# Attention with three score buffers, one bank of sums, four-block units taken in twos, and a last router stage of two tiles

**Profile.** The page is one execution under the profiler, slowest core; times in us unless marked ns, Lnnn a source line. Parts: engine busy times, 40 slices in busy tenths (PEclk is TensorE's granted clock), DMA queues, the critical chain, the costliest instruction groups (busy, mean ns, idle before and its releaser), DMA issues.

```text
span 259.6 us, 6500 instructions
## 1 busy us (share of the span) xinstructions
PE 217.1 (84%) x2372; PEld 115.7 (45%) x2372; DVE 148.7 (57%) x516; ACT 183.5 (71%) x260; POOL 116.4 (45%) x197
## 2 busy tenths in 40 slices
PE   1494586999999999979999999999998278859970
PEld 0483472333334333314344243344342268869970
DVE  7988987511258841103324957756852657569960
ACT  1669658999999899967997878887987114414520
POOL 8300760557653442424651222626427004856783
PEclk9999789999999999979999999999999858979995
DMA  5400063333000033433579911102001620253332
GB/s 164 112 1 0 15 170 99 91 90 119 0 3 4 0 82 96 102 89 94 165 216 301 333 53 44 34 12 74 13 0 35 139 80 19 47 92 34 30 31 21
DMA packets 23562, 20.15 MB, mean 78 GB/s; under 512 B 3150, under 2 KB 19039, under 8 KB 23524
## 3 DMA queue, kind: packets, MB, share of 16 engines
q1 hardware_dynamic: 20452, 17.12, 24.0%
q0 software_dynamic: 3072, 2.54, 6.3%
HBM read 8.13 MB, written 5.34 MB: 52 GB/s over the span
## 4 chain that ended last, share of the span: by engine, by line
PE 62%; DVE 19%; ACT 6%; issue 5%; DMA 3%; POOL 2%; POOLq 1%; DVEq 0%; ACTq 0%
PE psO L1354 24%; PE psS L1323 15%; PE psS L1447 5%; PE psN L1369 4%; ACT pbuf L657 3%; PE psM L1501 2%; PE psM L1388 2%; PE psN L1501 2%; PE psM L1398 2%; PE psM L1393 2%; PE psS L1212 2%; DVE bst L705 2%; DMA dispatched_last<-h,slot 1%; DVE stack L733 1%; ACT xn L564 1%
## 5 line engine op out<-in xcount | busy, mean ns | idle before, releaser
L657 ACT ACTIVATE pbuf<-psS 128x1024 f32<-128x1024 f32 (+1 forms) x152 | 138.8, 1002 | 15.9 <-PE psS L1323 14.1
L1354 PE MATMUL psO<-pbuf,v 128*9 128x256 f32 (+1 forms) x1408 | 91.6, 345 | 0.8 <-POOL pbuf L515 0.7
L515 POOL TENSOR_SCALAR_AFFINE_SELECT pbuf<-pbuf 128x256 f32<-128x256 f32 x128 | 51.8, 425 | 87.4 <-ACT pbuf L657 87.0
L1323 PE MATMUL psS<-stack 64*128 64x512 bf16 (+3 forms) x384 | 58.1, 334 | 2.9 <-issue 1.8
L1354 PEld LDWEIGHTS psO<-pbuf,v 128*9 128x9 f32 x1408 | 26.2, 89 | 34.2 <-issue 26.2
L1323 PEld LDWEIGHTS psS<-stack 64*128 64x128 bf16 x384 | 15.4, 93 | 53.0 <-ACT pbuf L657 31.4
L542 POOL DMA_INDIRECT out<-ye,back x16 | 24.7, 1544 | 8.8 <-DVE ye L1153 5.0
L960 DVE RECIPROCAL rl<-psN 128x8 f32<-128x8 f32 (+1 forms) x24 | 5.3, 222 | 36.8 <-PE psN L1369 36.7
L677 ACT ACTIVATE qkn<-psS,b1c 128x128 f32<-128x128 f32 x32 | 10.0, 364 | 21.5 <-PE psS L1447 21.4
L949 DVE COPY ots<-psO 128x256 f32<-128x256 f32 (+1 forms) x24 | 12.2, 510 | 21.7 <-PE psO L1354 19.2
L1447 PE MATMUL psS<-xeT,stack 128*128 128x128 f32 x128 | 19.4, 301 | 3.5 <-DVE xeT L1086 3.5
(11 more groups left out here) (194 smaller groups left out, 274.6 us busy)
## 6 DMA issues: line engine op xcount, KB each, us to landing
stack<-parts SPq DMA_DIRECT2D x88, 64.0 KB, 2.1
stack<-in_L_ffn_w SPq DMA_DIRECT2D x16, 256.0 KB, 5.3
dispatched<-zeros SPq DMA_DIRECT2D x8, 132.0 KB, 1.9
dispatched_last<-zeros SPq DMA_DIRECT2D x8, 132.0 KB, 1.9
xe<-dispatched SPq DMA_DIRECT2D x4, 264.0 KB, 4.1
xt<-in_L_attn_x SPq DMA_DIRECT2D x2, 512.0 KB, 4.0
out<-xt SPq DMA_DIRECT2D x4, 256.0 KB, 3.7
stack<-dispatched_last SPq DMA_DIRECT2D x2, 264.0 KB, 3.4
```

The source lines that it names most:

```text
L515: ins = nc.gpsimd.affine_select(out=v, in_=v, compare_op=ALU.is_ge, fill=0.0, base=0, pattern=[[0, 2], [1, P]], channel_multiplier=-1)
L657: nc.scalar.activation(pbuf[n % NPB][:, :, 0:w], psS[n % 2][:, :, 0:w], ACT.Exp).then_inc(s_exp, 1)
L1323: ins = T_.matmul(psS[n % 2][:, g, at:at + w], stack[b][rows, 1, p, j * P:j * P + P], stack[b][rows, 0, p, i0 * P:i0 * P + w], start=True, ...
L1354: ins = T_.matmul(dst, v9[:, b * NT + j, 2 * p + g, :], src[:, a0:a0 + step * (k - 1) + 1:step, :], start=(u == 0), stop=(u == len(units) ...
```

**Starting point.**

| | before |
|---|---|
| time, median of 3 runs (lowest, highest) | 264.47 us (261.63, 264.55) |
| the profiled execution: its time, its span | 261.32 us, 259.6 us |
| TensorE matmul busy | 217.1 us (84%) |
| VectorE, ScalarE, GpSimd busy | 148.7, 183.5, 116.4 us |
| exponentials of units: number, busy, first and last start | 152, 138.8 us, 42.2 and 197.7 us |
| values of units on TensorE: number, busy | 1408, 91.6 us |
| scores of units on TensorE: number, busy | 384, 58.1 us |
| chain that ended last: TensorE, VectorE, ScalarE | 62%, 19%, 6% of the span |

**Reference program.**

```python
h = _layernorm(x) * (1 + ca) + sa                       # ca, sa, ga, ... = silu(c) @ wmod, one row a batch
k, q = _layernorm(k, kln_w, kln_b), _layernorm(q, qln_w, qln_b)     # per head
dot = einsum('bqhs,bkhs->bhqk', q, k) * scale           # causal mask, then softmax
attn = softmax(where(causal, dot, -inf))
x = x + ga * (einsum('bhqk,bkhs->bqhs', attn, v) @ Wo + bo)
h = _layernorm(x) * (1 + cb) + sb
probs = softmax(h @ router_w); gate, idx = max(probs), argmax(probs)
pos = cumsum(one_hot(idx), axis=tokens) - 1             # over all 2048 tokens; kept where pos < capacity
x = x + gb * gate * expert_idx(h)                       # relu(h @ w1 + b1) @ w2 + b2
```

**Change tried.** The units are recut so that all 144 hold four blocks. Batch 1 is cut into three phases: tiles 0 to 3 for two pairs a round (4 rounds of 5 units), tiles 4 and 5 for four pairs a round (2 rounds of 11), tiles 6 and 7 for four pairs a round (2 rounds of 15); 16 rounds in all. There are three score buffers (`psS`) and five exponential buffers, and one bank of sums (`psV`); transposes to tokens go into `psM`, shared with the side steps. TensorE issues two units' scores, four units ahead, and then two units' values. The router has stages of 4, 4, 4, 2 and 2 tiles; two parts of a stage's work on VectorE (`rstd`, `centre`) have places of their own among the units. The zero writes to the experts' tensors come earlier in the queue.

```diff
-    ROUNDS = ([(0, p, ALL_QUERIES, 0, NT) for p in range(NP)]
-              + [(1, p, FIRST_HALF, 0, NT // 2) for p in range(NP)]
-              + [(1, p, SECOND_HALF, NT // 2, NT // 2) for p in range(NP)])
+    def first_tiles(p):
+        return [run(p, 1, 1, 2, 3) + run(p, 3, 3), run(p + 1, 1, 1, 2, 3) + run(p + 1, 3, 3),
+                run(p, 2, 2, 3) + run(p + 1, 2, 2, 3), run(p, 0, 0, 1, 2, 3), run(p + 1, 0, 0, 1, 2, 3)]
+    def two_tiles(p0, i):
+        ones = sum((run(p, i + 1, i + 1) for p in range(p0, p0 + 4)), [])
+        twos = sum((run(p, j, i, i + 1) for p in range(p0, p0 + 4) for j in range(i, -1, -1)), [])
+        return [ones] + [twos[k:k + 4] for k in range(0, len(twos), 4)]
+    ROUNDS = ([(0, whole(p), place_whole) for p in range(NP)]
+              + [(1, first_tiles(p), place_first) for p in range(0, NP, 2)]
+              + [(1, two_tiles(p, 4), place_two) for p in range(0, NP, 4)]
+              + [(1, two_tiles(p, 6), place_two) for p in range(0, NP, 4)])
...
-    STAGES = TT // 4
+    STAGE = [(0, 4), (4, 4), (8, 4), (12, 2), (14, 2)]
...
+    AT = [(76, 0, "turn"), (78, 1, "turn"), (82, 0, "project"), (87, 0, "rstd"), (88, 1, "project"),
+          (92, 0, "centre"), (93, 0, "modulate"), (96, 0, "turn_h"), (97, 1, "rstd"), (98, 0, "logits"),
...
+          (134, 3, "logits"), (136, 3, "counts")]
...
-        psS = [ps("psS0", [P, 2, 512]), ps("psS1", [P, 2, 512])]
-        psO = [ps("psO0", [P, 512]), ps("psO1", [P, 512])]
-        psN = ps("psN", [P, 512])
+        psS = [ps(f"psS{i}", [P, 2, 512]) for i in range(NPS)]
+        psV = ps("psV", [P, 512])
         psM = ps("psM", [P, 512])
+        psN = psS[2][:, 0, :]
+        psO = [psV, psS[2][:, 1, :]]
...
-        NPB = 4
+        NPB = 5
...
             def copy_sums(r):
...
-                V.tensor_copy(ots[:, r % 2, cols], psO[r % 2][:, cols]).then_inc(o_cp, 1)
+                V.tensor_copy(ots[:, r % 2, :], psV[:, :]).then_inc(o_cp, 1)
...
+            for n in range(0, TOTAL, 2):
...
+                for m in (n, n + 1):
+                    if m + 1 in FIRST:
+                        copy_sums(WHERE[m][0])
+                for m in (n, n + 1):
+                    side(m)
+                for m in (n, n + 1):
+                    if m in TOKENS_AT:
+                        divide(TOKENS_AT[m])
...
             def scores(n):
...
-                    pe.wait_ge(s_exp, n - 1)
+                    pe.wait_ge(s_exp, n - NPS + 1)
...
             def values(n):
...
-                    if r >= 2:
-                        pe.wait_ge(o_cp, r - 1)
+                    if r:
+                        pe.wait_ge(o_cp, r)
...
-            def to_tokens(n):
-                pe.wait_ge(o_cp, n + 1)
+            def to_tokens(r, parts, steps):
+                pe.wait_ge(o_cp, r + 1)
+                pe.wait_ge(o_n, r)
+                if steps:
+                    pe.wait_ge(t_v, steps)
+                pe.wait_ge(b_v, parts)
+                for c in range(4):
+                    ins = T_.transpose(psM[:, P * c:P * c + P], ots[:, r % 2, P * c:P * c + P], ident[:, :])
...
             for b in range(B):
                 modulation_rows(b)
-                scores(b)
-            for n in range(-1, TOTAL):
...
-                if 2 <= n + 3 < TOTAL:
-                    scores(n + 3)
...
-                values(n)
+            for n in range(LEAD):
+                scores(n)
+            for n in range(0, TOTAL, 2):
...
+                for m in (n + LEAD, n + LEAD + 1):
+                    if m < TOTAL:
+                        scores(m)
+                for m in (n, n + 1):
+                    values(m)
+                for m in (n, n + 1):
+                    kind, k = SIDE.get(m, (None, 0))
+                    if kind == "parts":
+                        transpose_parts(k, tokens_before(m))
+                    elif kind not in (None, "rows", "bias"):
+                        router(kind, k, tokens_before(m))
+                for m in (n, n + 1):
+                    if m in TOKENS_AT:
+                        to_tokens(TOKENS_AT[m], parts_before(m), steps_before(m))
```

More of the change, by code:

```diff
@@ L57, in adaln_block @@
     STACK_DMAS = [2 * TERMS - ON_POOL, 2 * TERMS]
[L58 to L69, removed]
@@ L70, in adaln_block, with run, whole @@
-    ROUNDS = ([(0, p, ALL_QUERIES, 0, NT) for p in range(NP)]
-              + [(1, p, FIRST_HALF, 0, NT // 2) for p in range(NP)]
-              + [(1, p, SECOND_HALF, NT // 2, NT // 2) for p in range(NP)])
+    def run(p, j, *tiles):
+        return [(p, j, i) for i in tiles]
+    def whole(p):
+        return [run(p, 0, 0, 1, 2, 3), run(p, 0, 4, 5, 6, 7), run(p, 1, 1, 2, 3) + run(p, 3, 3),
+                run(p, 1, 4, 5, 6, 7), run(p, 2, 2, 3) + run(p, 6, 6, 7), run(p, 2, 4, 5, 6, 7),
+                run(p, 3, 4, 5, 6, 7), run(p, 4, 4, 5, 6, 7), run(p, 5, 5, 6, 7) + run(p, 7, 7)]
@@ new lines, in place_whole, with place_first, place_two @@
+    def place_whole(p, i):
+        return STRIP[i], i // 2
+    def place_first(p, i):
+        return STRIP[i], 2 * (p % 2) + i // 2
+    def place_two(p, i):
+        return STRIP[i] ^ (p % 2), p % 4
+    STRIP = [(0, 1, 1, 0)[i % 4] for i in range(NT)]
+    PLACE = [2 * (i // 2) + STRIP[i] for i in range(NT)]
+    assert sorted(PLACE) == list(range(NT))
+    ROUNDS = ([(0, whole(p), place_whole) for p in range(NP)]
+              + [(1, first_tiles(p), place_first) for p in range(0, NP, 2)]
+              + [(1, two_tiles(p, 4), place_two) for p in range(0, NP, 4)]
+              + [(1, two_tiles(p, 6), place_two) for p in range(0, NP, 4)])
@@ L73, in adaln_block @@
     NR = len(ROUNDS)
-    NU = [len(r[2]) for r in ROUNDS]
+    NU = [len(r[1]) for r in ROUNDS]
     FIRST = [sum(NU[:r]) for r in range(NR + 1)]
@@ L95, in adaln_block @@
[L95 to L98, removed]
-    ON_PE = [step for step in ORDER if step[1] != "modulate"]
-    SIDE = {(0, 2): ("rows", 0), (3, 2): ("parts", 0), (3, 6): ("parts", 1), (4, 2): ("parts", 2),
-            (4, 6): ("parts", 3), (5, 2): ("bias", 0), (5, 6): ("bias", 1)}
@@ L104, in adaln_block @@
[L104 to L109, removed]
+    BLOCKS = [ROUNDS[r][1][u] for r, u in WHERE]
+    assert sorted((ROUNDS[r][0],) + k for n, (r, u) in enumerate(WHERE) for k in BLOCKS[n]) == [
+        (b, p, j, i) for b in range(B) for p in range(NP) for j in range(NT) for i in range(j, NT)]
@@ new lines, in adaln_block, with runs @@
+    assert all(len(k) == 4 for k in BLOCKS) and TOTAL % 2 == 0
+    TOKEN_UNIT = 3
+    LEAD, NPS = 4, 3
+    def masked(n):
+        return any(j == i for _, j, i in BLOCKS[n])
+    def runs(blocks, joins):
+        found = []
+        for k in range(len(blocks)):
+            if k and joins(blocks[k - 1], blocks[k]):
+                found[-1][1] += 1
+            else:
+                found.append([k, 1])
+        return found
+    STAGE = [(0, 4), (4, 4), (8, 4), (12, 2), (14, 2)]
+    STAGES = len(STAGE)
@@ new lines, in adaln_block @@
+    STAGE_ROUND = [NP, NP, NP + 4, NP + 6, NP + 8]
+    FILL_UNITS = {n: k for k, n in enumerate((1, 3, 6, 10, 12, 15, 19, 21))}
+    STEPS = ["turn", "project", "modulate", "turn_h", "logits", "counts"]
+    AT = [(76, 0, "turn"), (78, 1, "turn"), (82, 0, "project"), (87, 0, "rstd"), (88, 1, "project"),
+          (92, 0, "centre"), (93, 0, "modulate"), (96, 0, "turn_h"), (97, 1, "rstd"), (98, 0, "logits"),
+          (100, 2, "turn"), (101, 1, "centre"), (102, 0, "counts"), (104, 2, "project"), (105, 1, "modulate"),
+          (108, 1, "turn_h"), (109, 2, "rstd"), (110, 1, "logits"), (112, 1, "counts"), (114, 2, "centre"),
+          (115, 2, "modulate"), (118, 2, "turn_h"), (120, 3, "turn"), (122, 2, "logits"), (124, 3, "project"),
+          (126, 2, "counts"), (127, 3, "rstd"), (128, 3, "centre"), (129, 3, "modulate"), (130, 3, "turn_h"),
+          (134, 3, "logits"), (136, 3, "counts")]
@@ new lines, in adaln_block @@
+    ORDER = [(stage, step) for _, stage, step in AT if step not in ("rstd", "centre")] + [(STAGES - 1, step) for step in STEPS]
+    ON_PE = [step for step in ORDER if step[1] != "modulate"]
+    SIDE = {1: ("rows", 0), 25: ("parts", 0), 28: ("parts", 1), 34: ("parts", 2), 37: ("parts", 3),
+            42: ("bias", 0), 46: ("bias", 1)}
+    for n, stage, step in AT:
+        SIDE[n] = (stage, step)
+    TOKENS_AT = {FIRST[r] + TOKEN_UNIT: r - 1 for r in range(1, NR)}
+    assert B == 2 and NT == 8 and len(set(SIDE)) == len(AT) + 7 and not set(TOKENS_AT) & set(SIDE)
@@ new lines, in adaln_block, with steps_before, parts_before, tokens_before @@
+    ROUTER_EXP = {n + 3: stage for n, stage, step in AT if step == "logits"}
+    SCATTERS = {n: 1 for n in (106, 107, 108, 109, 116, 117, 118, 119, 129, 130, 131, 132, 139, 140)}
+    def steps_before(n):
+        return max([0] + [ORDER.index((stage, step)) + 1 for at, stage, step in AT
+                          if at // 2 <= n // 2 and (stage, step) in ON_PE])
+    def parts_before(n):
```

(220 more changed lines are left out.)

103 lines of the change are left out of this document (38 added, 65 removed).

**Estimate beforehand.** It took ScalarE's exponentials and TensorE together as the bound. First batch minus 3 us, second minus 8, tail minus 4 and modulation rows plus 1 summed to minus 14, from 264.5 to about 250 us, range 242 to 260.

**Outcome.** Run time went up by 8.9%.

The changed kernel takes 285.86 us (median of four, 283.43 to 287.82) against 263.24 us for the kernel before (261.63 to 264.55): 1.0895 of its time, 95% interval 1.0823 to 1.0968. It is slower by 9%, where 250 us were forecast. The changed kernel's own runs lie up to 4 us apart, so differences of a few us are rough.

The account below looks back on a forecast made before the run.

Parts of the forecast that it names:

- First batch minus 3 us: First 72 units: at ScalarE's 0.91 us each they take 65 us against about 69 before, minus 3 us.
- 0.8 us of TensorE a unit, second batch minus 8 us.: Second batch's 72 units: 0.8 us of TensorE each, plus router steps, transposes and bank waits, 78 us against 86.
- 2 us of waits for the single bank: Second batch: waits for the single bank of sums add about 2 us to its forecast 78 us.
- Tail minus 4 us.: Last copy of sums to last scatter's issue, 21 us: two scatters and half of several steps go, minus 4 us.
- The way to the other side: Single bank at 16 round ends and shared bank stop TensorE, some 30 places, 1 us each: 280 us; slower over 2%: 0.09.

**Why the prediction was wrong.**

The main cause of the measured outcome: the change left waits in the order of its work that the engines reach before what they wait for is there, and these cost more than the change saves. Mended in three places (the quads waited for one by one, the router's exponential two units later, VectorE's side steps moved from ahead of the bank's copies), with the recut, the three score buffers, the single bank and the twos all kept, the kernel took 257.8 us instead of 284.2, 0.982 of the kernel before. So neither the single bank nor the third buffer nor the recut has to make it slower; what each is worth by itself no run took apart.

- **"First batch minus 3 us"**, 72 units at ScalarE's pace of 0.91 us. The stretch to the eighth copy of sums grew by 13.7 us instead. 11.4 us are the wait for all four quads ahead of the second batch's first scores; I had read the loop over the quads in the diff without asking when the last transfer lands. Both profiles show it issued at 123 to 124 us, while the units need only the first quad at 114. Waiting quad by quad alone gave 276.4 us, minus 7.9. The rest of the step failed too. ScalarE had waited for scores only 2.0 us in all there before, so faster units on TensorE could win little; and the first 72 exponentials by themselves took 71.6 us from the first's start to the last's, 69.1 before. The longest stop among them is the single bank's, whose copy stood behind the first part of the second batch's queries and keys (timeline of TensorE, then of ScalarE):

```profile
74.43 0.62 PE L1421 MATMUL psV<-pbuf,v 128*9 128x256 f32 x8 [3.24 <-DVE ots L986]
```

```profile
75.41 1.94 ACT L697 ACTIVATE pbuf<-psS 128x1024 f32<-128x1024 f32 x2 [2.75 <-PE psS L1390]
```

- **"0.8 us of TensorE a unit, second batch minus 8 us."** The price held only where TensorE was fed and at its upper clock: 0.77 us a unit, 0.87 before. Over the whole second batch it did not (windows view of scores, then of values, before and after: window; length; TensorE, weight loads; granted clock; DMA):

```profile
114.00:200.40 86.40, 29.76 (x192) 7.90 (x190) 0.98 0.36 105
114.00:200.40 86.40, 48.83 (x732) 13.25 (x732) 0.98 0.36 105
```

```profile
125.40:230.50 105.10, 25.62 (x288) 10.90 (x288) 0.89 0.20 59
125.40:230.50 105.10, 46.74 (x1092) 28.38 (x1092) 0.89 0.20 59
```

The same blocks kept TensorE busy for 78.6 us before and 72.4 after, 1.0 us for each of the 72 units and not 0.8. The granted clock fell from 0.98 to 0.89. The larger fault is that the sum took TensorE alone as the path and ScalarE as always fed. ScalarE stops in its order in front of the router's small exponential, 13.3 us in four stops against 0.9 us in one before. Moving it two units later alone gave 276.6 us, minus 7.6. With pairs, "three units behind" no longer means what it meant with single units: TensorE does two units' values, about 1 us, and then the logits, 1 us, while ScalarE has one or two exponentials in hand. The third buffer does not help there, because it is the reader of the buffers that stands.
- **"2 us of waits for the single bank"** in the second batch. It was mis-sized: 6.0 us there, 9.7 us in all units, 4.2 us the longest. Each copy takes 0.69 us; the waits are long where VectorE has a chain of steps in front of it. Moving those steps, with the last stages' scatters behind them, gave minus 4.9 us alone (279.3 us) and minus 9.0 on top of the other two edits.
- **"Tail minus 4 us."** The direction was right, the size half: from the last copy to the end 59.2 us became 51.2. To the last scatter's issue, the stretch that the sum was about, 21.0 us became 15.4. The other 2.4 us were not in the sum: before, TensorE stood 3.5 us between the two halves of the experts until the last scatter had landed; its chain went through a transfer of 3.75 us and a read of 3.06 us. Now the last two tiles' scatters land while the first half computes, and from 244.6 us the chain stays on TensorE, as the chain of waits of the changed kernel shows:

```profile
240.29 1.91 PE psS L1514 x8
...
244.58 1.13 PE psS L1569 x8
...
245.82 0.89 PE psS L1514 x8
246.72 0.89 PE psM L1569 x8
...
247.72 0.89 PE psS L1514 x8
```

- **The way to the other side** named in the prediction, the bank and VectorE stopping TensorE at some 30 places of 1 us for a time of 280 us, landed near the measured time by luck for the greater part: its own mechanism is five waits of 9.7 us in all. The two larger waits were not in it.

Why the kernel with all three edits gains only 1.8%: its units seem no faster in all than before. From the first exponential to the last copy of sums its profiled execution took 163.9 us, the kernel before 158.2 (differences of start times); that execution was the slowest of four, 2.9 us over the median, so some 161 us are an estimate for the others. The gain is the tail's 8 us. A fourth router stage now lies between the units, and ScalarE and TensorE still wait for VectorE and GpSimd; which of these holds the units back no run shows.

The Trainium skill, Perfetto Trace Analysis, Optimization Strategy, says to look for the gaps on the engine that matters and for the semaphore that ends each. The trace agrees: such gaps, traced to three kinds of waits and mended, gave back 26.5 us, while busy times had shown nothing.

**What to carry to other kernels.**

When work is regrouped, distances in an engine's order ("three units later") change their meaning: for every wait that stands in a queue, ask when its releaser is done in the new order, and what stands behind it. One wait for everything is only free if the last of it is there. A buffer more does not help an engine that stops in its own order, and a single buffer costs its copy plus whatever its copier is doing.

**What the runs showed of the hardware.**

A stop can cost TensorE more than its length, through its clock. The windows view of the changed kernel (window; length; busy time of TensorE, its weight loads, VectorE, ScalarE, GpSimd; granted clock; DMA):

```profile
100.00:112.00 12.00, 10.68 (x164) 4.50 (x158) 1.93 (x4) 11.85 (x14) 4.66 (x12) 1.00 0.39 95
...
125.40:129.30 3.90, 3.89 (x34) 1.28 (x38) 0.00 (x0) 2.50 (x3) 1.43 (x4) 0.50 0.40 124
133.00:145.00 12.00, 11.10 (x168) 6.46 (x168) 3.83 (x9) 10.23 (x11) 6.33 (x17) 1.00 0.34 106
...
165.40:168.70 3.30, 3.25 (x42) 1.91 (x44) 0.00 (x0) 2.79 (x3) 1.85 (x5) 0.55 0.00 0
```

TensorE ran at the upper level, 2.4 GHz, up to the wait for the quads. It did nothing for 11.4 us, and came back at the lower one, 1.2 GHz (granted 0.50), where a pair's values took 1.83 us from start to start instead of 0.98; from 133 us it was back at 1.00. Behind ScalarE's stop at 164 us, where TensorE had lain idle for some 2 us, the clock is again near the lower level (0.55) and a pair's values took 1.82 us. The mean granted clock fell from 0.942 before to 0.896, and was 0.929 with the wait for the quads split and the router's exponential moved. With the wait split alone it was 0.888, so the long stop is not the only source. In the second batch, granted 0.98 before and 0.89 after, the lower level held for an estimated 23 of 105 us where it had held for 3 of 86 (twice what is missing from 1.00); that cost TensorE half of its work in that time at most, some 10 us. The Trainium skill, TensorE: Matmul & The Clock Gate, What's actually happening, says that the lower clock is the idle state and that activity releases the upper one. The trace agrees: 0.50 straight after the long stop, 1.00 in the windows of steady work.
